# Two small-head attentions of an eight-stage kernel in units of four heads and 128 queries

**Profile.** The page is one execution under the profiler, slowest core; times in us unless marked ns, Lnnn a source line. Parts: engine busy times, 40 slices in busy tenths (PEclk is TensorE's granted clock), DMA queues, the critical chain, the costliest instruction groups (busy, mean ns, idle before and its releaser), DMA issues. The chain is left out here.

```text
span 639.3 us, 8932 instructions; the slowest of 8 cores (635.1 to 639.3 us)
## 1 busy us (share of the span) xinstructions
PE 491.1 (77%) x3130; PEld 227.7 (36%) x3130; DVE 356.7 (56%) x771; ACT 326.6 (51%) x527; POOL 282.7 (44%) x208
## 2 busy tenths in 40 slices
PE   0399999873734899999999943285867999998486
PEld 0153333231621344444544422122533533322254
DVE  2688888103854665556565027423647988860174
ACT  1487777841333244444443513322646977779353
POOL 1067685301610057777877830020331776670024
PEclk9999999985556799999999965557885999999689
DMA  7300210004000100000000000001001011110000
GB/s 169 90 2 11 57 54 33 8 0 103 1 0 0 35 1 1 1 1 0 1 2 2 2 10 0 1 1 58 14 5 51 0 55 38 51 39 19 2 0 10
DMA packets 10318, 14.77 MB, mean 23 GB/s; under 512 B 3533, under 2 KB 4946, under 8 KB 10146
## 3 DMA queue, kind: packets, MB, share of 16 engines
q1 hardware_dynamic: 10274, 14.20, 8.7%
HBM read 14.07 MB, written 0.13 MB: 22 GB/s over the span
## 5 line engine op out<-in xcount | busy, mean ns | idle before, releaser
L553 DVE TENSOR_REDUCE a_mx<-a_ps_m 128x1 f32<-128x400 f32 (+1 forms) x256 | 140.1, 573 | 27.8 <-PE a_ps_m L398 24.9
L474 ACT ACTIVATE a_prob<-a_ps_s 128x1024 f32<-128x1024 f32 (+1 forms) x104 | 105.3, 1022 | 34.7 <-PE a_ps_s L372 32.4
L1134 DVE TENSOR_REDUCE a_mx<-a_ps_m 128x1 f32<-128x400 f32 (+1 forms) x128 | 70.8, 572 | 40.2 <-PE a_ps_m L1019 39.1
L398 PE MATMUL a_ps_m<-a_k,a_q_max 128*128 128x400 f16 (+1 forms) x256 | 85.3, 348 | 10.0 <-issue 4.9
L1082 ACT ACTIVATE a_prob<-a_ps_s 128x1024 f32<-128x1024 f32 (+1 forms) x56 | 53.9, 963 | 63.2 <-PE a_ps_s L996 62.5
L1184 POOL TENSOR_TENSOR a_sum_w<-a_sum_w,a_prob 128x1024 f32<-128x1024 f32 x32 | 75.2, 2350 | 13.8 <-ACT a_prob L1082 12.5
L384 PE MATMUL a_ps_o<-a_prob,a_v 128*32 128x256 f32 (+1 forms) x832 | 66.0, 391 | 1.8 <-ACT a_acc L519 1.6
L372 PE MATMUL a_ps_s<-a_q_exp,a_k 128*128 128x512 f16 (+1 forms) x208 | 62.2, 381 | 1.4 <-POOL a_q_exp L342 1.4
L1008 PE MATMUL a_ps_o<-a_prob,ctx_v 128*64 128x256 f32 (+1 forms) x416 | 57.3, 393 | 0.0
L242 POOL TENSOR_SCALAR a_raw_w<-a_raw_w 128x512 f32<-128x512 f32 (+1 forms) x24 | 36.7, 1528 | 35.0 <-ACT f_w L234 35.0
L398 PEld LDWEIGHTS a_ps_m<-a_k,a_q_max 128*128 128x128 f16 x256 | 25.1, 98 | 71.7 <-DVE a_mx L553 39.0
(11 more groups left out here) (376 smaller groups left out, 844.5 us busy)
## 6 DMA issues: line engine op xcount, KB each, us to landing
a_raw_w<-in_f_wg SPq DMA_DIRECT2D x7, 256.0 KB, 3.8
a_raw_w<-in_f_wu SPq DMA_DIRECT2D x7, 256.0 KB, 2.9
a_raw_w<-in_f_wd SPq DMA_DIRECT2D x7, 256.0 KB, 2.8
a0n_stage<-in_ctxT SPq DMA_DIRECT2D x2, 400.2 KB, 7.4
weights<-in_a_wq SPq DMA_DIRECT2D x2, 256.0 KB
weights<-in_a_wk_a SPq DMA_DIRECT2D x2, 256.0 KB
weights<-in_a_wv_a SPq DMA_DIRECT2D x2, 256.0 KB
weights<-in_f_we SPq DMA_DIRECT2D x1, 512.0 KB
```

The lines of the kernel that those rows point to most:

```text
L398: nc.tensor.matmul(ps_m[op["count"]["mm"] % 2 ^ 1][:, 0:n], q_max[:, op["par"], op["j"], q * P:(q + 1) * P], k16[:, op["g"], k0:k0 + n], s ...
L474: nc.scalar.activation(prob[0:n, (op["count"]["qk"] - 1) % 4, :], ps_s[op["count"]["qk"] % 2 ^ 1][0:n, :], ACT.Exp).then_inc(ex, 1)
L553: nc.vector.reduce_max(mx[:, op["q"], op["j"], op["piece"]:op["piece"] + 1], ps_m[op["count"]["mm"] % 2 ^ 1][:, 0:n], AX.X).then_inc(mr, 1)
L1134: nc.vector.reduce_max(mx[:, op["q"], op["j"], op["piece"]:op["piece"] + 1], ps_m[(op["count"]["mm"] - 1) % MB][:, 0:n], AX.X).then_inc(mr, 1)
```

**Timings so far.**

| what | value |
|---|---|
| median of three runs | 641.2 us (640.97 to 665.46) |
| the profiled execution | 641.08 us, span of its slowest core 639.3 us |
| PE busy over the span | 491.1 us (77%) |
| DVE busy over the span | 356.7 us (56%) |
| ACT busy over the span | 326.6 us (51%) |
| POOL busy over the span | 282.7 us (44%) |
| mean granted TensorE clock, cores | 0.856 to 0.862 |

**Reference program.**

```python
qh = (q @ Wq + bq).reshape(B, LQ, HEADS, D_K).transpose(0, 2, 1, 3)
kh = (k @ Wk + bk).reshape(B, LKV, HEADS, D_K).transpose(0, 2, 1, 3)
vh = (v @ Wv + bv).reshape(B, LKV, HEADS, D_K).transpose(0, 2, 1, 3)
scale = 1.0 / np.sqrt(D_K)
scores = jnp.einsum('bhqd,bhkd->bhqk', qh, kh) * scale
attn = jax.nn.softmax(scores, axis=-1)
out = jnp.einsum('bhqk,bhkd->bhqd', attn, vh)
```

**Change tried.** The unit of work becomes four heads and 128 queries: eight units of 16 M each, with the exponential over two context tiles at a time instead of one. The queries are written straight into diagonal blocks by VectorE from PSUM, one block tile that serves M and S; the negated maxima are added as four single-row copies by ScalarE into the same tile. Values are nine columns a head (eight and a one) instead of 32, projected for all heads at once. The low half of later keys is made wholly by GpSimd. The loading block and the two normalization blocks are folded into the attentions: in the first, the transposed context is loaded on ScalarE's queue from the start, in two halves, while SyncE's queue brings x, the key weights and then the rest. The output bias of a0 is added to x beforehand, and the final projection goes by halves of the queries. The core of the diff (lines that only declare or rename are left out; what the new lines replace is in the listing above):

```diff
+    G, HV, MROW = H // HG, DH + 1, 0
...
+    CHUNKS = [list(range(2 * c, min(2 * c + 2, KT))) for c in range(-(-KT // 2))]
...
-        k16 = sb("k16", [P, G, LK], F16)
...
+        k16, v = sb("k16", [P, G, LK], F16), sb("v", [P, KT, H * HV])
+        kf, kneg = sb("kf", [P, KB, 401]), sb("kneg", [P, 401], F16)
...
+        qx_low, qneg, q16 = sb("qx_low", [P, S]), sb("qneg", [P, S], F16), sb("q16", [P, G, HG, S], F16)
...
+        LEAD = 4.5
+        head = -KT - LEAD
+        timed = [(head - 3, dict(kind="Q1", g=0)), (head - 2.9, dict(kind="QD", g=0))]
+        early = [dict(kind="K0", g=0, piece=k) for k in range(NP_)]
+        values = [dict(kind="V", triple=k) for k in range(len(TRIPLES))]
+        keys = [dict(kind="K", g=n, piece=k) for n in range(1, G) for k in range(NP_)]
+        early += [op for pair in zip(values, keys) for op in pair] + keys[len(values):]
...
+            timed.append((head - 1 + 0.1 * i if i < 4 else head + 0.7 + (i - 4) * 0.72, op))
...
+        for u in range(G * QT):
+            base = KT * u
+            window = base + head
+            f = dict(u=u, g=u // QT, q=u % QT, par=u % 2)
+            q2 = dict(kind="Q2", **f)
+            timed += [(base - LEAD - 0.1, dict(kind="MF", **f)), (base - LEAD + 0.2, q2)]
+            if u and f["q"] == 0:
+                timed += [(window - 3, dict(kind="Q1", g=f["g"])), (window - 2.9, dict(kind="QD", g=f["g"]))]
+            pieces = [(j, k) for k in range(NP_) for j in range(HG)]
+            for i, (j, k) in enumerate(pieces):
+                timed.append((window + i * KT / len(pieces), dict(kind="M", j=j, piece=k, first=i == 0, **f)))
+            for k in range(NCH):
+                timed += [(base + 2 * k - 2, dict(kind="S", chunk=k, queries=q2, **f)), (base + 2 * k + 0.5, dict(kind="PV", chunk=k, **f))]
+            timed.append((base + KT - 0.4, dict(kind="A", **f)))
+            if f["g"] == G - 1:
+                timed += [(base + KT + 1.6, dict(kind="T", **f)), (base + KT + 4.6, dict(kind="W", **f)), (base + KT + 6.6, dict(kind="O", **f))]
...
+            if first:
+                sp.dma_start(g.x[:, :, :], first["x"]).then_inc(x_in, 16)
+                sp.dma_start(g.cols[:, :], first["cols"]).then_inc(c_in, 16)
+                w.load_each(sp, "wk_a", "wk_b")
+                sp.dma_start(g.ident[:, :], first["ident"]).then_inc(id_in, 16)
+                w.load_each(sp, "wq", "bq", "wv_a", "wv_b", "wo", "bo")
+                sp.dma_start(g.ctx_v[:, :, :], first["ctxV"]).then_inc(v_in, 16)
+            ahead.load(sp)
...
+                    pe.wait_ge(ctx_split, op["piece"] // 2 + 1)
+                    pe.wait_ge(ones_row, 1)
...
+                        pe.wait_ge(mf, at(op["queries"], "mf"))
+                        if op["u"] == 0:
+                            pe.wait_ge(k_zero, NP_)
+                            pe.wait_ge(pf, len(early) - NP_)
...
+                    for i, t in enumerate(CHUNKS[op["chunk"]]):
+                        n = rows(t)
+                        r = nc.tensor.matmul(slot[0:n, i * N:(i + 1) * N], k16[:, op["g"], t * P:t * P + n],
+                                             q16[:, op["g"], :, op["q"] * P:(op["q"] + 1) * P], start=True, stop=True)
...
+                    for i, t in enumerate(CHUNKS[op["chunk"]]):
+                        n = rows(t)
+                        for j in range(HG):
+                            h0 = (op["g"] * HG + j) * HV
+                            r = nc.tensor.matmul(ps_o[W * j:W * j + HV, 0:P], v[0:n, t, h0:h0 + HV],
+                                                 prob[0:n, m % PB, i * N + j * P:i * N + (j + 1) * P], start=t == 0, stop=t == KT - 1)
...
+                        pe.wait_ge(k_zero, op["piece"] + 1)
+                    elif op["g"] and op["q"] == 0 and op["j"] == 0:
+                        pe.wait_ge(kc, NP_ * (op["g"] - 1) + op["piece"] + 1)
...
+                        for i, t in enumerate(TRIPLES[op["triple"]]):
+                            n = rows(t)
+                            o = early_bank(op)[0:n, i * H * HV:(i + 1) * H * HV]
+                            nc.tensor.matmul(o, ctx_a[:, t * P:t * P + n], wv_a[:, :], start=True, stop=False)
+                            r = nc.tensor.matmul(o, ctx_b[:, t * P:t * P + n], wv_b[:, :], start=False, stop=True)
...
+                        for j in range(HG):
+                            r0 = W * j + MROW
+                            r = nc.tensor.matmul(ps_w[r0:r0 + 1, 0:P], negm[:, op["par"], j:j + 1], g.ident16[:, :], start=True, stop=True)
...
+                for h, (c0, n) in enumerate(HALVES):
+                    for part in range(2):
+                        act.dma_start(stage[part * DC:(part + 1) * DC, c0:c0 + n], first["ctxT"][:, c0:c0 + n]).then_inc(ctx_in[h], 16)
...
+                    act.wait_ge(ctx_in[h], 32)
+                    nc.scalar.activation(g.ctx_hi[:, c0:c0 + n], stage[:, c0:c0 + n], ACT.Copy).then_inc(ctx_cast, 1)
...
+                    if op["index"] >= KB:
+                        act.wait_ge(kc, op["index"] - KB + 1)
+                    n = PIECES[op["piece"]][1]
+                    nc.scalar.activation(kf[:, op["index"] % KB, 0:n], early_bank(op)[:, 0:n], ACT.Copy).then_inc(pf, 1)
...
+                elif k == "Q1":
+                    act.wait_ge(mj, at(op, "mj"))
+                    if op["g"]:
+                        act.wait_ge(qb, op["g"])
+                    nc.scalar.activation(qneg[:, :], ps_w[:, 0:S], ACT.Identity, bias=bqn[:, op["g"]:op["g"] + 1],
+                                         scale=g.cols[:, 9:10]).then_inc(qn, 1)
+                    act.wait_ge(qn, op["g"] + 1)
+                    nc.scalar.activation(qx_low[:, :], qneg[:, :], ACT.Identity, bias=bqs[:, op["g"]:op["g"] + 1]).then_inc(qx, 1)
+                elif k == "Q2":
+                    act.wait_ge(mj, at(op, "mj"))
+                    for j in range(HG):
+                        r0 = W * j + MROW
+                        r = nc.scalar.activation(q16[r0:r0 + 1, op["g"], j, op["q"] * P:(op["q"] + 1) * P], ps_w[r0:r0 + 1, 0:P], ACT.Copy)
+                    r.then_inc(mf, 1)
...
+                    dve.wait_ge(qx, op["g"] + 1)
+                    dve.wait_ge(zeroed, op["g"] + 1)
+                    for j in range(HG):
+                        part = slice(W * j, W * j + W)
+                        r = nc.vector.scalar_tensor_tensor(q16[part, op["g"], j, :], ps_w[part, 0:S], g.cols[part, 1:2], qx_low[part, :], ALU.mult, ALU.add)
+                    r.then_inc(qb, 1)
+                    dve.wait_ge(qb, op["g"] + 1)
+                    dve.sem_inc(mf, 1)
...
+                    if op["u"] >= 2:
+                        dve.wait_ge(mj, at(sides["Q2", op["u"] - 2], "mj"))
+                    nc.vector.tensor_reduce(negm[:, op["par"], :], mx[:, op["par"], :, :], AX.X, ALU.max, negate=True).then_inc(nm, 1)
...
+                nc.gpsimd.memset(q16[:, n, :, :], 0.0).then_inc(zeroed, 1)
+            if first:
+                nc.gpsimd.memset(g.wvo[:, :, :, :], 0.0)
...
+                    pool.wait_ge(pf, op["place"] - NP_ + 1)
+                    (k0, n), b = PIECES[op["piece"]], op["index"] % KB
+                    if op["index"]:
+                        pool.wait_ge(kc, op["index"])
+                    nc.gpsimd.tensor_scalar(kneg[:, 0:n], kf[:, b, 0:n], g.cols[:, 2:3], None, ALU.mult).then_inc(kn, 1)
+                    pool.wait_ge(kn, op["index"] + 1)
+                    nc.gpsimd.tensor_tensor(k16[:, op["g"], k0:k0 + n], kf[:, b, 0:n], kneg[:, 0:n], ALU.add).then_inc(kc, 1)
...
-        with nc.Block() as block:
-            @block.sync
...
-                sp.dma_start(g.x[:, :, :], a["x"]).then_inc(arrived, 16)
-                sp.dma_start(g.ident[:, :], a["ident"]).then_inc(arrived, 16)
-                sp.dma_start(g.cols[:, :], a["cols"]).then_inc(arrived, 16)
-                sp.dma_start(g.blocks32[:, :], a["blocks"]).then_inc(arrived, 16)
-                sp.dma_start(g.ctx_v[:, :, :], a["ctxV"]).then_inc(arrived, 16)
-                w.load(sp)
-                sp.wait_ge(arrived, 80)
...
-        wk[DC:, :, 24] = 1
+        wk[DC:, :, 0] = 1
```

More of the change, by code:

```diff
@@ L90, in __init__ @@
     def __init__(self, nc, stack, name, sources, views, room):
-        self.tile, self.loads, start = {}, [], 0
+        self.tile, self.loads, self.each, start = {}, [], {}, 0
+        self.nc, self.stack, self.name, self.sources = nc, stack, name, sources
         self.arrived = stack.enter_context(nc.semaphore(f"{name}_weights"))
@@ L103, in tiles, with load_each @@
         return [self.tile[n] for n in names]
+    def load_each(self, sp, *names):
+        for n in names:
+            self.each[n] = self.stack.enter_context(self.nc.semaphore(f"{self.name}_{n}_here"))
+            sp.dma_start(self.tile[n], self.sources[n]).then_inc(self.each[n], 16)
     def load(self, sp):
@@ L107, in load, with layer_norm @@
             sp.dma_start(dst, src).then_inc(self.arrived, 16)
```

(157 more changed lines are left out.)

269 lines of the change are left out of this document (91 added, 178 removed).

**After the run.** The edit cost 1.8% of the run time.

The changed kernel takes 653.07 us (median, 652.6 to 656.71), the kernel before 641.22 us. The ratio is 1.0183, with a 95% interval from 1.0151 to 1.0215: it is slower by 1.8%.

A forecast was written before the change was run, and what follows sets the result against it. TensorE, working in order, was taken to set the pace of the reductions. About 42 us gained against about 14 us an attention added was taken as 27 us net, giving 614 us, range 596 to 634.

The forecast's parts named there:

- The sum itself: Over both attentions: about 42 us gained, about 14 us an attention added, taken as 27 us net.
- The part after the last maximum halves: End of each attention, without reductions: half as many exponentials, 9 us instead of 19, so 10 us gained in each.
- the final projection by halves: Final projection in each attention, done by halves of the queries: about 1 us gained in each.
- The first maximum 16 us earlier: Head of the first attention: context asked for from the start on its own queue, blocks merged; first maximum near 14 us.
- The second attention gains 4 us at its head: Second attention, with no context to load: about 4 us gained from the merged normalization.
- GpSimd's longer work on the later keys: Key work at the head: would take "some us" off the 27 us net gain; no exact size given.
- Spreading the queries into diagonal blocks on VectorE: Three later groups per attention: four pieces near 0.4 us after a wait on ScalarE, some 2 us added for each group.
- The chain from a unit's last maximum: Last maximum to first scores, eight times instead of four, less time to hide it: 1 us a unit, 8 per attention.
- TensorE's pace doesn't improve: Middle of the attentions: TensorE's columns stay the same, so its pace, read as 16 reductions in 10 us, does not improve.
- The strongest way to the other side: Value matmuls, twice as many: if each costs as before, some 0.4 us for each of 112 chunks; slower overall had 0.07.

**Why the prediction was wrong.**

The forecast was 614 us, 27 us faster; measured were 653.07 against 641.22 us, 12 us slower. The main cause is that TensorE, which goes through its work in order, came to stand behind two chains over other engines that the rewriting put into the middle of each attention, the part from the first maximum to the last. With twelve instead of six buffers for the keys that ScalarE hands to GpSimd, which takes one chain away, the kernel took 637.06 us (16.0 less); without the projection and spreading of the later head groups' queries, which takes the other away, 629.65 us (23.4 less); without both, 614.85 us (38.2 less), with the granted clock at 1.00 from 20 to 120 us.

By its parts, for both attentions together, the forecast had the heads 20 us shorter, the ends 22 us shorter, and 28 us added in the middles. Measured were 9 and 23 us shorter, and 41 us longer.

- **The sum itself: a slip.** The 42 us gained were counted for both attentions, the 14 us added for one only, though they were priced for each. With 28 us added the terms give 14 us net, about 627 us and not 614. The slip is 13 of the 39 us by which the measured time lies above the forecast; the rest is in the terms.
- **The part after the last maximum halves, 10 us in each attention: right.** It fell from 28.2 to 15.9 us and from 26.7 to 16.2 us; this holds the 1 us for the final projection by halves too.
- **The first maximum 16 us earlier, at 14 us: too much by 6.** It came at 20.2 us instead of 30.4. The context was cast 5.8 us earlier, at 11.6 us: half of it had landed at 7.3 us, but the cast stood in ScalarE's order behind work that waited for a matrix which landed at 10.5. Then VectorE had to split it, split the value weights, spread the queries for 1.96 us and finish the first keys for 2.26 us, one after the other, before its first reduction.
- **The second attention gains 4 us at its head: wrong.** From the end of the stage before to the first maximum it took 14.8 us instead of 13.7. Without a block of its own for the normalization some waits fell away, but ScalarE now loads two function tables (1.28 us each) before it casts the key weights (VectorE made these casts before), and the spreading of the queries waits for projection, two ScalarE passes and 1.97 us of VectorE in a row, at the lower clock.
- **GpSimd's longer work on the later keys costs "some us" at the head: the step that failed first.** It was named and left out of the sum. Its price was never set beside the number of buffers: a key piece took GpSimd 2.5 us, ScalarE's copy of one took 0.5, and only six of the twelve pieces could stand between them. So ScalarE waited, the copies of the maxima waited behind it in its order, and TensorE stood for 6.7 us from start to start in the first attention and 5.6 in the second; in the first, its wait over at 37.7 us, it worked on at a clock of 0.50 (1.2 GHz) until about 42 us. Twelve buffers, with GpSimd exactly as slow, gave 16.0 us back.
- **Spreading the queries into diagonal blocks on VectorE costs 2 us for each later group: mis-sized.** That is VectorE's work, 1.97 us, but not the price. VectorE first waited 1.00 us for ScalarE, TensorE ran out of PSUM banks after two more scores and stood for 2.83 us, and behind three of the six gaps the granted clock fell, so that stretches of 10 us had 0.83 to 0.85 on average. All that hangs on the later groups' queries, their own work included, was worth 23.4 us for six groups, 3.9 us each; the gaps themselves are 17 of it. With only the projection put further ahead, 8.2 us came back.
- **The chain from a unit's last maximum over the copies of its maxima to its first scores costs 1 us for each of eight units, 16 us in all: wrong the other way.** Apart from the first unit of each attention no gap of over 0.8 us stands before a unit's first scores.
- **TensorE's pace doesn't improve: right.** Where nothing waits, 15 reductions start in 10 us, against 14 or 15 before. The forecast read 16 before, which counts all instructions of VectorE in the stretch, and had the first attention end at about 138 us where its last addition ends at 143.1; neither enters its sum.
- **The strongest way to the other side, twice as many value matmuls, each as dear as before, and about 655 us (45 us on 614 would be 659): not what happened.** Sixteen half-width records hold TensorE for 0.56 us, eight full ones for 0.57. A time close to a rival's is no evidence for the rival; the timeline had to be read.

The Trainium skill, in "TensorE: Matmul & The Clock Gate", section "Architectural detail: the array is 16× 32×32, not 1× 128×128", says that ScalarE and VectorE take their instructions strictly first in, first out. The trace agrees: the maxima were on PSUM at about 30 us, and ScalarE copied them at 36.53 us, right behind the last of the key copies that waited for GpSimd.

The same page of the Trainium skill, section "Back-to-back issue gap", gives some 81 ns as a sustained spacing for pairs of a weight load and a matmul of 128 columns. By that page's figure, 16 pairs would be an estimated 1.3 us. Here 16 records, each with its weight load, took 0.56 us, 35 ns each, with the four heads' outputs in four groups of 32 PSUM partitions; for such a stream the measurement decides, and no run here shows the section's figure.

With both chains out of the way the kernel stands at 614.85 us, about where the forecast was, but this is luck and no confirmation of its sum: that run leaves the later groups' queries out, the sum held a slip of 13 us, the heads gave 11 us less than forecast, and the chain from the maxima cost some 16 us less.

**What to carry to other kernels.**

When work moves from one engine to another, compare the rates of the producer and the consumer with the number of buffers between them, and look at what else stands behind the waiting producer, in its order or by a semaphore: here six buffers for twelve pieces cost 16 us, and with twelve no wait was left. Work put into the order of an engine that frees buffers (VectorE's reductions) costs the work behind it the wait for its inputs as well as its duration, less what the free buffers cover: here 1.00 us of wait and 1.97 us of work made 2.83 us on TensorE. So its inputs should be asked for well ahead: asking three tile times earlier gave 8.2 us. A wait on TensorE can cost more than its length, since the work behind it may run at the lower clock: here for some 4 us after the wait that ended at 37.7 us.

**What the runs showed of the hardware.**

- Value matmuls with nine output rows in each of four column groups ran as fast per column when cut to half the width: 16 records of 128 columns in 0.56 us, against 8 of 256 columns with 32 output rows in 0.57 us.
- VectorE's 32-partition pieces of 256 elements took 0.48 us each, so four pieces, one for each head, took 1.97 us, while an addition over all 128 partitions and 256 elements, of two inputs in SBUF, took 0.43 us in the kernel before. ScalarE's copies of a single row of 128 took 0.27 us each.
- After the gap of 6.7 us, which ended at 37.7 us, the granted clock was 0.50 until about 42 us. Behind gaps of 2.83 us stretches of 10 us had 0.83 to 0.86 in some cases and 1.00 in others (three and three in the changed kernel). With the projection put earlier, gaps of 2.1 to 2.25 us left it at 1.00 in the first attention (50 to 110 us), but behind one of 2.18 us in the second, from 514.5 to 516.7 us, it was at 0.50 from 518 to 520 us. So the length of a gap alone did not tell whether the clock would fall.
